# Eight-core adaLN attention and expert layer: VectorE and GpSimd share the work ahead of the first exponential anew, and TensorE turns the tokens' low parts between the maxima

**Trace summary.** One profiled execution on the slowest core, in us unless ns is written; L12 is line 12 of the kernel. 1 busy time (PEld: TensorE's weight loads), 2 busy tenths in 40 slices (PEclk: granted clock), 3 DMA queues, 4 the chain that ended last, 5 costly groups with the idle time before them and its releaser, 6 DMA issues.

```text
span 285.4 us, 5087 instructions; the slowest of 8 cores (284.1 to 285.4 us)
## 1 busy us (share of the span) xinstructions
PE 267.3 (94%) x1427; PEld 226.5 (79%) x1427; DVE 208.5 (73%) x384; ACT 178.0 (62%) x226; POOL 86.5 (30%) x113
## 2 busy tenths in 40 slices
PE   1497999989999999999999999999999999998986
PEld 1285789978878888888888888888888899996766
DVE  4587865686878668868888888889888544566871
ACT  2676665555665675576556766666666677754661
POOL 5268576760000000000000699999500000000210
PEclk9999999999999999999999999999999999999999
DMA  5950000000000000000039100000000000000000
GB/s 154 240 105 3 0 0 2 0 4 0 0 2 1 0 2 1 0 2 0 0 92 288 65 0 3 0 0 3 1 0 2 1 0 2 0 3 0 0 5 20
DMA packets 3875, 7.16 MB, mean 25 GB/s; under 512 B 620, under 2 KB 2440, under 8 KB 3464
## 3 DMA queue, kind: packets, MB, share of 16 engines
q1 hardware_dynamic: 3848, 6.84, 8.7%
HBM read 6.69 MB, written 0.13 MB: 24 GB/s over the span
## 4 chain that ended last, share of the span: by engine, by line
PE 87%; DMA 3%; DVE 3%; issue 3%; ACT 2%; SPq 1%; DVEq 0%; ACTq 0%
PE psum L1179 11%; PE psum L1314 10%; PE psum L1313 10%; PE psum L1315 10%; PE psum L1345 10%; PE psum L1346 10%; PE psum L1355 10%; DMA wk<-wk_dram 3%; PE psum L1108 3%; PE psum L1253 2%; PE psum L1096 2%; PE psum L1102 1%; DVE max_parts L842 1%; PE psum L1241 1%; PE psum L1430 1%
## 5 line engine op out<-in xcount | busy, mean ns | idle before, releaser
L842 DVE TENSOR_REDUCE max_parts<-psum 128x1 f32<-128x512 f32 x128 | 86.7, 689 | 33.9 <-PE psum L1179 31.1
L667 ACT ACTIVATE probs<-psum 128x1024 f32<-128x1024 f32 x63 | 64.8, 1028 | 63.9 <-PE psum L1315 62.6
L356 DVE TENSOR_TENSOR p_low<-probs,p_high 128x1024 fp32r<-128x1024 f32 x58 | 74.8, 1289 | 10.3 <-ACT p_high L672 9.5
L672 ACT CAST p_high<-probs 128x1024 fp32r<-128x1024 f32 x63 | 66.3, 1053 | 8.8
L1313 PE MATMUL psum<-q_high,zt_high 128*128 128x512 f32 (+1 forms) x160 | 59.8, 373 | 0.0
L1314 PE MATMUL psum<-q_low,zt_high 128*128 128x512 f32 (+1 forms) x160 | 55.7, 348 | 0.0
L1315 PE MATMUL psum<-q_high,zt_low 128*128 128x512 f32 (+1 forms) x160 | 55.6, 348 | 0.0
L1345 PE MATMUL psum<-p_high,zv_high 128*128 128x512 f32 (+1 forms) x160 | 53.4, 347 | 0.0
L1346 PE MATMUL psum<-p_high,zv_low 128*128 128x512 f32 (+1 forms) x160 | 53.4, 347 | 0.0
L1179 PE MATMUL psum<-zt_high,q_high 128*128 128x512 f32 x128 | 51.0, 401 | 1.7 <-DVE max_parts L842 1.3
L1355 PE MATMUL psum<-p_low,zv_high 128*128 128x512 f32 (+1 forms) x160 | 40.4, 350 | 0.0
(11 more groups left out here) (146 smaller groups left out, 287.6 us busy)
## 6 DMA issues: line engine op xcount, KB each, us to landing
w<-w_dram SPq DMA_DIRECT2D x3, 1024.0 KB, 10.7
x<-x_dram SPq DMA_DIRECT2D x4, 256.0 KB, 4.0
wv<-wv_dram SPq DMA_DIRECT2D x1, 512.0 KB, 11.0
wout_pairs<-wout_dram SPq DMA_DIRECT2D x2, 256.0 KB, 9.7
wmod<-wmod_dram SPq DMA_DIRECT2D x1, 256.0 KB, 8.8
wk<-wk_dram SPq DMA_DIRECT2D x1, 256.0 KB, 9.4
wq_t<-wq_t_dram SPq DMA_DIRECT2D x1, 256.0 KB, 10.1
wk<-wk_dram SPq DMA_DIRECT2D x1, 192.0 KB, 8.6
```

The lines of the kernel that those rows point to most:

```text
L356: engine.tensor_tensor(p_low[:, s % SLOTS, :], probs[:, s % 2, :], p_high[:, s % SLOTS, :].bitcast(F32), ALU.subtract).then_inc(low_ok[by], 1)
L667: act.activation(probs[:, s % 2, :], psum[:, SCORE + 2 * (s % 2):SCORE + 2 * (s % 2) + 2, :] .rearrange("p a n -> p (a n)"), ACT.Exp, scal ...
L672: act.copy(p_high[:, s % SLOTS, :], probs[:, s % 2, :]).then_inc(high_ok, 1)
L842: dve.tensor_reduce(max_parts[:, g % 2, n:n + 1], aux_bank(work), AX_X, ALU.max).then_inc(aux_taken, 1)
```

**Timings so far.**

- median of three runs: 287.07 us
- profiled execution, its own time / its span on the slowest core: 286.95 us / 285.4 us
- spans of the eight cores: 284.1 to 285.4 us
- granted TensorE clock: 0.999 to 1.000
- busy share of the span: PE, PEld, DVE, ACT, POOL: 94%, 79%, 73%, 62%, 30%
- chain that ended last: PE, DMA, DVE, issue, ACT: 87%, 3%, 3%, 3%, 2%
- table loads on ScalarE in the first 9 us: two, 1.28 us each

**Task.**

```python
mod = (_silu(L0_c) @ L0_wmod).reshape(1, 6, 1, -1)     # sa, ca, ga, sb, cb, gb
# ga, gb keep their signs and are at least 0.25 in size
h = _layernorm(x) * (1 + ca) + sa
x = x + ga * attention(h, W_qkv, W_out)                # 16 heads of 64, 2048 tokens, float32
h = _layernorm(x) * (1 + cb) + sb
x = x + gb * ffn(h, Wg, W1, W2, W3)                    # 8 experts, the top 2
```

**Patch.**

- ScalarE loads one table at the start, not two: silu is worked out from an exponential by three operations on VectorE.
- The roots of chunks 0 to 2 are improved on GpSimd (seven operations a chunk), that of the last chunk on VectorE between its tiles. The sixteen tiles are shared anew: VectorE 10, GpSimd 3, ScalarE 3; VectorE takes the statistics of all chunks before its tiles of chunks 1 to 3.
- GpSimd splits the unturned tokens chunk by chunk into high and low parts. TensorE turns these low parts (16 more transposes, eight ahead of the first step and four in each of steps 0 and 1), and ScalarE copies them out. The second copy of the turned tokens and the subtraction on GpSimd go.
- Eight units, not nine, stand ahead of the first step; the weight products for later groups stand between them, in banks 0, 2 and 7. The low part of the first queries is taken after the units, that of the second in step 1.
- TensorE does 23 products of constants, which nothing reads, in its first idle times. The first score product is with the queries' low part, and the wait for the negative maxima is behind it. The first piece of the query weights is loaded one place earlier, and the later modulation weights two.

```diff
-START_UNITS = UNITS_H + 1
-UNITS_BY_STEP = [3] + [4] * 5 + [3] * 2 + [2] * (STEPS - 8)
+START_UNITS = UNITS_H
+UNITS_BY_STEP = [4] * 6 + [3] * 2 + [2] * (STEPS - 8)
...
-NORM_BY = [["dve", "pool", "pool", "pool"]] * (KEY_CHUNKS - 1) + [["dve", "dve", "pool", "pool"]]
+NORM_BY = [["pool", "pool", "pool", "dve"], ["dve", "dve", "act", "act"], ["dve", "dve", "dve", "act"], ["dve"] * 4]
...
-START_FILLS = {"mods": 0, "bk_first": 4, "m_first": 5, "own": 2, "bk0": 1, "q0": 7, "z0": 0, "m0": 3, "z1": 1, "mods2": 6,
-               "z2": 2, "z3": 3, "q1": 6, "m1": 7}
-BETWEEN = {2: "z2", 3: "z3", 6: "q1"}
-START_AUX = (AUX, AUX + 1, START_FILLS["q0"])
-LATER = {1: "q2", 2: "bk1", 3: "m2", 4: "bv0", 5: "bv1", 9: "vo0", 12: "q3", 13: "m3", 15: "q4", 16: "vo1", 17: "vo2",
+START_FILLS = {"mods": 0, "bk_first": 4, "own": 2, "m_first": 5, "z0": 0, "q0": 7, "z1": 1, "z2": 2, "bk0": 0, "z3": 3,
+               "low0": 2, "low1": 3, "m0": 0, "m1": 2, "q1": 6, "low2": 7, "low3": 7}
+START_AUX = (AUX, AUX + 1, START_FILLS["z1"])
+MODS2_BANK = START_FILLS["q1"]
+IDLE_BANK, IDLE_WORK = START_FILLS["z3"], (11, 5, 7)
+LATER = {2: "q2", 3: "bk1", 4: "m2", 5: "bv0", 6: "bv1", 9: "vo0", 12: "q3", 13: "m3", 15: "q4", 16: "vo1", 17: "vo2",
          20: "q5", 21: "q6", 23: "vo3", 24: "q7"}
...
             wk_pairs(0)
+            wq_pairs(0)
             rows_in(1)
-            wq_pairs(0)
             rows_in(2)
             rows_in(3)
+            sp.dma_start(wmod[:, 2 * P:6 * P], WMOD[:, 2 * P:6 * P]).then_inc(wmod_in[1], 16)
             wk_pairs(1)
             wq_pairs(1)
-            sp.dma_start(wmod[:, 2 * P:6 * P], WMOD[:, 2 * P:6 * P]).then_inc(wmod_in[1], 16)
             wk_pairs(2)
...
-            for t in norm_tiles["pool"]:
-                pool.wait_ge(shift_ok, t // 4 + 1)
-                pool.tensor_scalar(z_aug[:, t, 1:P], x[:, t, 1:P], rstd[:, t:t + 1], shift[:, t:t + 1], ALU.mult, ALU.add
-                                   ).then_inc(normed["pool"], 1)
-            for n in range(KEY_CHUNKS):
-                cols = slice(BANK * n, BANK * (n + 1))
-                pool.wait_ge(staged, n + 1)
-                pool.tensor_tensor(zt_low[:, cols], staging(n), zt_high[:, cols].bitcast(F32), ALU.subtract
-                                   ).then_inc(zt_low_ok, 1)
-            pool.wait_ge(zv_high_ok, 1)
-            pool.tensor_tensor(zv_low[:, :, :], z_aug[:, :, :], zv_high[:, :, :].bitcast(F32), ALU.subtract
-                               ).then_inc(zv_low_ok, 1)
+            def chunk_root(n):
+                tiles = slice(4 * n, 4 * n + 4)
+                r, v, w, cube, more, minus = (a[:, tiles] for a in (rstd, half_var, newton, root_cube, root_more, shift))
+                if n == 0:
+                    pool.wait_ge(mv_ok, 1)
+                pool.wait_ge(half_ok, n + 1)
+                pool.tensor_scalar(minus, mv[:, tiles, 0], -1.0, None, ALU.mult).then_inc(chunk_steps, 1)
+                pool.wait_ge(root_ok, n + 1)
+                pool.tensor_tensor(w, r, r, ALU.mult).then_inc(chunk_steps, 1)
+                pool.tensor_tensor(cube, r, v, ALU.mult).then_inc(chunk_steps, 1)
+                pool.tensor_scalar(more, r, 1.5, None, ALU.mult).then_inc(chunk_steps, 1)
+                pool.wait_ge(chunk_steps, CHUNK_OPS * n + 3)
+                pool.tensor_tensor(cube, cube, w, ALU.mult).then_inc(chunk_steps, 1)
+                pool.wait_ge(chunk_steps, CHUNK_OPS * n + 5)
+                pool.tensor_tensor(r, cube, more, ALU.add).then_inc(chunk_steps, 1)
+                pool.wait_ge(chunk_steps, CHUNK_OPS * n + 6)
+                pool.tensor_tensor(minus, minus, r, ALU.mult).then_inc(chunk_steps, 1)
+            def normalise(n):
+                pool.wait_ge(chunk_steps, CHUNK_OPS * n + 6)
+                for t in [t for t in norm_tiles["pool"] if t // 4 == n]:
+                    pool.tensor_scalar(z_aug[:, t, 1:P], x[:, t, 1:P], mv[:, t, 0:1], rstd[:, t:t + 1], ALU.subtract, ALU.mult
+                                       ).then_inc(normed["pool"], 1)
+            def values_high(n):
+                tiles = slice(4 * n, 4 * n + 4)
+                for by, tiles_by in norm_tiles.items():
+                    done = sum(t < 4 * (n + 1) for t in tiles_by)
+                    if done:
+                        pool.wait_ge(normed[by], done)
+                pool.wait_ge(consts, 6)
+                pool.tensor_copy(zv_high[:, tiles, :], z_aug[:, tiles, :]).then_inc(zv_high_ok, 1)
+            def values_low(n):
+                tiles = slice(4 * n, 4 * n + 4)
+                pool.wait_ge(zv_high_ok, n + 1)
+                pool.tensor_tensor(zv_low[:, tiles, :], z_aug[:, tiles, :], zv_high[:, tiles, :].bitcast(F32), ALU.subtract
+                                   ).then_inc(zv_low_ok, 1)
+            chunk_root(0)
+            normalise(0)
+            values_high(0)
+            chunk_root(1)
+            chunk_root(2)
+            values_low(0)
+            for n in range(1, KEY_CHUNKS):
+                values_high(n)
+                values_low(n)
...
-            act.preload_act_table_set("silu_and_others")
+            act.preload_act_table_set("natural_log_exp_and_others")
             act.wait_ge(c_in, 16)
...
                 inverse_root(n + 1, slice(4 * n, 4 * n + 4))
-            act.preload_act_table_set("natural_log_exp_and_others")
+            def normalise(n):
+                act.wait_ge(chunk_steps, CHUNK_OPS * (n + 1))
+                for t in [t for t in norm_tiles["act"] if t // 4 == n]:
+                    act.activation(z_aug[:, t, 1:P], x[:, t, 1:P], ACT.Identity, bias=shift[:, t:t + 1], scale=rstd[:, t:t + 1]
+                                   ).then_inc(normed["act"], 1)
...
             act.wait_ge(consts, CONST_EPS)
             chunk_root(0)
+            modulation()
             act.wait_ge(zeroed, 1)
             key_weights(slice(0, 1), filled_by("bk_first")[:, 0:P], act_took)
+            act.wait_ge(silu_c_ok, 1)
+            act.activation(c_wide[:, :], ones[:, :], ACT.Copy, scale=silu_c[:, 1:2]).then_inc(c_wide_ok, 1)
             chunk_root(1)
-            query_key_weights(slice(0, 1), filled_by("m_first")[:, 0:2 * P], act_took)
             bank = filled_by("own")
             act.activation(a_own[:, :], bank[:, 0:OWN], ACT.Identity, bias=mods[:, 0:1], scale=mods[:, 1:2]).then_inc(act_took, 1)
+            query_key_weights(slice(0, 1), filled_by("m_first")[:, 0:2 * P], act_took)
             chunk_root(2)
+            turned_tokens(0)
+            normalise(1)
+            chunk_root(3)
+            start_queries(0)
+            normalise(2)
+            turned_tokens(1)
+            turned_tokens(2)
             key_weights(slice(1, 4), filled_by("bk0")[:, 0:3 * P], act_took)
-            start_queries(0)
-            chunk_root(3)
...
-            turned_tokens(0)
+            turned_tokens(3)
+            turned_lows(0)
+            later_modulation()
+            turned_lows(1)
             query_key_weights(slice(1, 2), filled_by("m0")[:, 0:2 * P], act_took)
-            turned_tokens(1)
-            stage(0)
-            bank = filled_by("mods2")
-            act.copy(mods[:, 2:3], bank[:, 0:1])
-            act.add(mods[:, 3:4], bank[:, 1:2], 1.0)
-            act.copy(gate_rows[:, :], bank[:, P:3 * P]).then_inc(act_took, 1)
-            stage(1)
-            for n in range(2, KEY_CHUNKS):
-                turned_tokens(n)
-                stage(n)
-            for by, tiles in norm_tiles.items():
-                act.wait_ge(normed[by], len(tiles))
-            act.wait_ge(consts, 6)
+            query_key_weights(slice(2, 4), filled_by("m1"), act_took)
             start_queries(1)
-            act.copy(zv_high[:, :, :], z_aug[:, :, :]).then_inc(zv_high_ok, 1)
-            query_key_weights(slice(2, 4), filled_by("m1"), act_took)
...
-                if s < 2:
-                    act.wait_ge(zt_low_ok, 2 * (s + 1))
-                else:
+                if s >= 2:
                     wait_low(act, s - 2)
                 act.activation(probs[:, s % 2, :], psum[:, SCORE + 2 * (s % 2):SCORE + 2 * (s % 2) + 2, :]
                                .rearrange("p a n -> p (a n)"), ACT.Exp, scale=DH ** -0.5).then_inc(expd, 1)
+                if s < 2:
+                    turned_lows(2 + s)
...
+            def last_chunk_root(k):
+                tiles = slice(4 * (KEY_CHUNKS - 1), KT)
+                r, w, v = (a[:, tiles] for a in (rstd, newton, half_var))
                 if k == 0:
...
+                    dve.wait_ge(root_ok, KEY_CHUNKS)
+                    dve.tensor_tensor(w, r, r, ALU.mult).then_inc(last_root, 1)
+                elif k == 1:
+                    dve.wait_ge(half_ok, KEY_CHUNKS)
+                    dve.wait_ge(last_root, 1)
+                    dve.tensor_tensor(w, w, v, ALU.mult).then_inc(last_root, 1)
                 else:
...
+                    dve.wait_ge(last_root, 2)
```

(217 more changed lines are left out.)

59 lines of the change are left out of this document (16 added, 43 removed).

**Predicted.** Once the scores run, TensorE was taken to bound the kernel (87% of the chain of waits). An earlier first score (2.5 us) less work given back (1.1) left 1.4 us net: 285.7 us, range 284.5 to 287.2.

**After the run.** Change in run time: +1.0%.

The kernel after the change takes 290.2 us (median of four, 289.82 to 290.95) beside 287.19 for the kernel before; the ratio is 1.0103, with a 95% interval of 1.0073 to 1.0134. The forecast was 285.7 us, with a range up to 287.2.

The account below looks back on a forecast made before the run.

Parts of the forecast that it names:

- The first root comes near 8 instead of 10.2 us: At the start: taking out the second table load brings the first root from 10.16 to near 8.
- VectorE needs about 3.7 us for nine tiles and a root, so that the first maximum starts near 18.7: Before the scores: nine tiles of 344 ns and one root on VectorE; first maximum some 1.6 us earlier.
- First score near 24.9: First score matmul, 27.21 before, starts near 24.9, without the ninth maximum and weight product ahead: 2.3 to 2.7 us gained.
- the forecast had 6.2: First maximum (18.7) to first score (24.9): eight maxima 5.1 us; maximum over parts, turn and queries' low part about 1.0.
- Given back in the first two steps: Eight new transposes and the ninth maximum: about 1.5 us of TensorE against some 0.5 us idle; 1.1 us subtracted.
- the forecast gain of 1.4 us: Whole kernel: net gain 2.5 - 1.1 = 1.4 us; faster by over 0.2% given 0.70.
- The way to the other side: GpSimd's small operations take twice as long, first maximum again 20.3, transposes paid in full: 287.9; slower by over 0.2%: 0.14.

**Why the prediction was wrong.**

The main cause of the measured 290.2 us is that GpSimd splits tokens while VectorE still normalises, and VectorE's short operations are held up until the GpSimd instructions beside them end. With one wait that keeps GpSimd's splits behind VectorE's last tile, the ratio to the kernel before fell from 1.0103 to 1.0022, the first score came 2.7 us earlier (28.41 to 25.75 on the cores with the longest spans), and the longest span (median of the executions) went from 288.0 to the 285.3 us of the kernel before. What is left of the 1.0103, 0.2%, lies around the spans (2.3 us against 1.5) and is not explained by any run.

**"The first root comes near 8 instead of 10.2 us."** Right: one table load is gone, the root of the first chunk stood at 7.6 us, and VectorE's statistics of the second chunk began at 10.2.

**"VectorE needs about 3.7 us for nine tiles and a root, so that the first maximum starts near 18.7."** This is the step that failed. The durations were taken from the trace before, 344 ns a tile, where the GpSimd instructions beside them were single tiles of about 0.5 us each. That trace already held a faint sign: the root's product with the half variance took 0.32 and 0.34 us in two chunks, both while GpSimd normalised, and 0.15 and 0.14 in the two others, one of them also beside GpSimd:

```profile
18.56 0.34 DVE L777 TENSOR_TENSOR newton<-newton,half_var 128x4 f32<-128x4 f32 x1
```

After the change one tile took 1.42 us, one 0.70, and an operation on four elements 1.25; they ended together with GpSimd's subtractions (1.28 and 1.26 us) and its cast (0.61). The nine tiles and the root took 5.7 us and not 3.7, and the first maximum started at 20.55. With GpSimd held back the same instructions took 0.34, 0.34 and 0.16 us, the nine tiles and the root 2.9, and the first maximum started at 17.99. The Trainium skill, "SBUF — State Buffer", section "Who interferes with whom", states that only a pair of ports that VectorE and GpSimd share causes contention, and that it is an exclusive lock; that a `tensor_tensor` of VectorE with both inputs in SBUF contends with GpSimd's reads; and that on trn2 `tensor_reduce` never does. The traces agree: the four-element product waited 1.1 us. In the trace before, eight maxima took 5.10 us in a row, at the pace of 0.64 us each, beside GpSimd's subtractions for the tokens' low parts:

```profile
20.54 4.99 POOL L453 TENSOR_TENSOR zt_low<-probs,zt_high 128x512 fp32r<-128x512 f32 x4
```

**"First score near 24.9."** It came at 28.41, 3.5 us later than forecast. Of these, 1.9 are the late first maximum. Some 1.1 to 1.3 of the rest are a second effect that the prediction did not have: TensorE ran out of work for 2.80 us, and on five of the eight cores the granted clock then stood at 0.50 for some three microseconds (20 to 23 us on the slowest), so that VectorE's maxima waited for TensorE three times. From the first maximum to the first score these five took 7.7 to 7.9 us, the three others 6.6; the forecast had 6.2. On the three cores where it did not fall behind the gap the spans are 286.5, 286.6 and 286.6 us, on the five others 287.3 to 288.1. The gap alone does not decide it: it was 2.75 and 2.76 us on two of the three as well. With the gap filled by 12 products of constants, and GpSimd as in the change, no clock fell behind 16 us, the first score came at 26.5 on one core (26.3 to 27.6 over the eight), the median span of the cores was 1.0 us shorter (286.4 against 287.4) and the ratio was 1.0064 (1.0039 to 1.0089). The Trainium skill, "TensorE: Matmul & The Clock Gate", section "What's actually happening", states that the array's default is the throttled state and that activity releases it; the traces agree in so far as this fall came behind the gap and not where the gap was filled.

**"Given back in the first two steps: 1.5 us of TensorE's work against 0.5 of idle time, 1.1 us."** (The two terms leave 1.0.) The measured loss between the first score and the second turn of the maxima is 1.5 us (12.7 against 11.1), but not for that reason. With six of the eight transposes left out the stretch was 12.7 us as before, and the kernel not faster (1.0134, 1.0119 to 1.0150). These steps follow VectorE, whose row of maxima has few gaps. The two timelines divide the loss so: the twelfth maximum and its wait, 0.96 us; the first maximum behind the first score 0.25 later (1.65 us against 1.40), and the last two maxima 0.34 later. The second queries' low part also stood among the maxima, where the kernel before had it in a wait for TensorE. It took the place of another low part of 0.69 us, of a later group, which moved one step on, so that by itself it adds nothing to the 1.5. But with it put back into the wait, on top of GpSimd's wait, the stretch shortened from 12.7 to 12.3 us, the longest span from 285.3 to 284.8, and the ratio from 1.0022 to 1.0006 (0.9996 to 1.0017), where the two intervals overlap. That span is 0.6 us below that of the kernel before: the forecast gain of 1.4 us is there in part, and is lost again around the spans.

**"The way to the other side: GpSimd's small operations take twice the time, the first maximum is again at 20.3, 287.9 us."** The start of the maxima was nearly right (20.55), but by luck: the mechanism was another. The small operations took 0.20 to 0.24 us each and held VectorE up by 0.21 in all; the large ones beside them did the harm. And the 287.9 us held nothing for the clock.

What stays open: what lies around the spans. It was 1.5 to 1.6 us in every execution of the kernel before, 1.6 to 1.7 with the gap filled by products of constants, and 1.7 to 2.9 in the change and the other experiments; no run isolates why. The division of the 1.5 us in the first steps is read from two timelines: neither the twelfth maximum nor the new order of the first score's products was changed by itself. Nor was it tried to make the GpSimd splits short instead of late, which would hold the first maxima up less.

**What to carry to other kernels.**

Work moved to GpSimd is not priced by its own duration while VectorE works in SBUF beside it: a short VectorE instruction can take as long as the GpSimd instruction that it meets, here 1.3 us, so long GpSimd instructions belong beside VectorE's reductions from PSUM. Before work is moved away from an engine, look where it stood: an operation that lay in a wait costs nothing until it is moved among work that sets the pace. And extra TensorE work in a stretch that follows VectorE may be free, whereas a new gap in TensorE can cost more than its length through the clock, here 1.1 to 1.3 us more. Last, compare the spans as well as the times: with GpSimd's splits held back the kernel is no slower than the kernel before in its longest span (285.3 us both) and yet 0.2% slower in time.

**What the runs showed of the hardware.**

- An operation of VectorE on 128 x 4 elements took 1.00 to 1.29 us beside a GpSimd subtraction of 128 x 512 (1.26 to 1.32 us), and 0.16 without it. Statistics of VectorE beside GpSimd's cast (11.75 and 11.89 us on core 1) kept their 0.87 us for four.
- The granted clock fell to 0.50 behind a gap of 2.56 us on one core and stayed up behind one of 2.76 on another, in the same execution. A fall between 11 and 16 us, while the start still waited for VectorE and GpSimd, cost nothing that can be seen in the change: the core that had it ended at 286.6 us, like the two that kept full clock throughout (286.5 and 286.6). Where 12 products of constants had filled the idle time behind it, the two cores that had it ended 0.6 to 1.2 us behind the six others.
- Twelve float32 products of 128 x 128 took 2.84 us at full clock, 22 took 5.07: 0.23 to 0.24 us each, two matmul instructions in the trace.
- Seven GpSimd operations on 128 x 4 elements took 1.7 us with their waits (12.47 to 14.15), about as long as the statistics of a chunk on VectorE (11.75 to 13.42).
